# Two graph layers on one core: the head's weight work and the order of the queues are changed, and d = x - n moves from GpSimd to VectorE

## The chip, the cores and the metric

One NeuronCore of a Trainium2 chip runs the whole kernel. The metric is the device time of one execution in microseconds (us). The engines are named as in the profile: PE (TensorE), DVE (VectorE), ACT (ScalarE), POOL (GpSimd) and SP (SyncE, used for DMA). A difference of about 1% is what a measurement of this kernel can tell.

## What is computed

32 graphs of 256 nodes with 128 features go through two layers, each with a residual and a layer norm behind it:

```
xc   = relu(bn2(conv17(relu(bn1(conv1(x))))) + x)          # over the nodes, 17 taps
s    = x @ w_se.T + b_se;  A = exp(-|s_n - s_m|^2) * adj
xn   = A @ relu(x @ w_msg.T + b_msg)
r, z = sigmoid(gates of [xc, xn] and x)
n    = tanh(gi_n + r * gh_n)
x1   = layernorm(x + (1 - z) * n + z * x)
out  = layernorm(x1 + relu(((1 + eps) * x1 + adj @ x1) @ W1 + b1) @ W2 + b2)
```

## The kernel before, in words

The 32 graphs are taken in 16 pairs (PAIRS); one pair gives a tile of 128 features by 512 columns. The 17-tap convolution is done for two pairs at a time (a quad, q = i // 2) by evaluation at seven points: plus and minus of 1, 2 and 0.5, called plus(0), minus(0), plus(1) and so on, and infinity. For each point VectorE makes a combination v of the first convolution's result (v_unit_first and v_unit_last for 1, v_other for 2 and 0.5, v_infinite). ACT copies its upper part to v_hi (v_first, L601) and VectorE forms the rest, v_lo (v_second, L855), in groups 0 to 3, of which group 3 is infinity. PE multiplies by the tap combinations (point, L1141 to L1143: three products, hi by hi, hi by lo, lo by hi) and VectorE gathers the results (conv_pair L870, conv_sum L883, conv_out_infinite L891). Nearly every f32 product is such a set of three split products.

Every engine has its own program, a list in an order written out by hand, and engines wait for one another by semaphores. The loop over i = 0 to 15 stands once per engine. In each iteration PE does turn_lr, one point, turn_y (the transpose of yT of the iteration before, L1360), distances, turn_x, another point, turn_adj, x_gates, first_conv, neighbours, aggregate (both L1343), x_reset_gate, gin_hidden, the gates from xn and xc, messages (L1269) and gin_out (L1400). In an even iteration point_infinite stands behind aggregate. In an odd one the points belong to the next quad (ahead), and point_minus(ahead, 1) stands behind x_reset_gate.

On VectorE an iteration begins with state_out(i - 1): L945 and L947 make yT = 4x - (z + 1)d from d = x - n. POOL makes d (L518) from n_t, which ACT's tanh L633 writes. Behind it come the layer norm's statistics, x_lo (L786), conv_pair, mask (L919), adj_diagonal (L926) and the rest of the convolution; new_gate (L937, L940) then makes the input of the tanh, message_out the next messages, and ln2_residual (L987), which waits for gin_out's product (gin_done), ends the iteration.

The head is what runs before the loop and within iteration 0. The weights are turned by PE in ten waves of three or four blocks of 128x128 (turn_wave, L1213); ACT copies the upper part to w_hi (copy_wave, L670) and VectorE forms w_lo (split_wave, L792). The tap combinations of point 1 are made on POOL (L446 to L452), those of 2 and 0.5 on VectorE (L799 to L808). The batch norm's terms pass from VectorE (L1000) to POOL (bn_r, L451) and back (L1002 to L1006).

## Time and profile before

| | |
|---|---|
| median of 3 runs | 475.83 us (472.82 to 476.18) |
| the profiled execution | 472.43 us, span 470.6 us |
| busy: PE, DVE, ACT, POOL | 413.3, 341.1, 265.7, 127.5 us |
| mean granted PE clock | 0.965 of full speed |

The profile is of one execution. Its times are from the start of the span. The busy time of PE is modelled at the ends of products, and an engine that is idle costs nothing where it is not waited for.

### The profile page before, as it was taken

Reading aid. Unit: us, or ns where it says so; the run is one execution under the profiler, and the core shown is the slowest. Engines: PE = TensorE matmul, PEld = TensorE weight load, DVE = VectorE, ACT = ScalarE, POOL = GpSimd, SP = SyncE. Lnnn points to the kernel's source line nnn. Section 1 sums busy time; section 2 is a strip of 40 time slices with the busy share of each in tenths; the row PEclk is TensorE's granted clock in tenths of the full one; section 3 lists DMA queues with packets and bytes.
Section 4 is the critical chain, followed back from the end, with each engine's and each line's share of the span. In section 5 each row is a group of like instructions: output and inputs, shape, how many; then the busy total and the mean of one; then the engine's idle time right before and its main releaser. Section 6 shows DMA issues by size and latency. Waiting matters only on the chain.

```text
span 470.6 us, 7189 instructions
## 1 busy us (share of the span) xinstructions
PE 413.3 (88%) x2464; PEld 363.6 (77%) x2464; DVE 341.1 (72%) x732; ACT 265.7 (56%) x504; POOL 127.5 (27%) x317
## 2 busy tenths in 40 slices
PE   2686778999998999989998999899998998897962
PEld 1576757888977988978978897798897887886742
DVE  4658576779677977788866967797778876665354
ACT  3263336557674767556665767476755655554533
POOL 8314003132231414050504123141405050412133
PEclk9988889999999999999998999999999999898897
DMA  7500200102020202020200102010101010000001
GB/s 210 181 22 2 68 1 22 46 22 68 15 77 2 67 24 68 24 67 24 70 22 24 68 10 81 1 46 22 46 24 45 24 45 24 1 24 0 24 0 45
DMA packets 14921, 19.47 MB, mean 41 GB/s; under 512 B 1011, under 2 KB 10630, under 8 KB 14758
## 3 DMA queue, kind: packets, MB, share of 16 engines
q1 hardware_dynamic: 14590, 17.77, 11.5%
q10 hardware_dynamic: 168, 1.12, 0.7%
q0 software_dynamic: 128, 0.13, 0.4%
q8 instruction: 20, 0.33, 0.3%
q14 instruction: 15, 0.12, 0.1%
HBM read 14.82 MB, written 4.19 MB: 40 GB/s over the span
## 4 chain that ended last, share of the span: by engine, by line
PE 49%; DVE 26%; ACT 14%; issue 6%; POOL 3%; DMA 1%; DVEq 0%; POOLq 0%; ACTq 0%
PE ps L1141 8%; PE ps L1143 8%; PE ps L1142 8%; PE ps L1343 6%; DVE ev L839 3%; PE ps L1400 3%; POOL d L518 2%; PE ps L1299 2%; ACT late L662 2%; PE ps L1310 2%; ACT v_hi L601 2%; DVE yc L883 2%; PE ps L1360 2%; PE ps L1269 2%; DVE v_t L819 2%
## 5 line engine op out<-in xcount | busy, mean ns | idle before, releaser
L1141 PE MATMUL ps<-v_hi,w_hi 128*128 128x256 f32 x272 | 84.8, 312 | 10.3 <-DVE v_lo L855 9.9
L518 POOL TENSOR_TENSOR d<-xT,n_t 128x512 f32<-128x512 f32 x15 | 19.2, 1282 | 231.9 <-ACT n_t L633 231.9
L1142 PE MATMUL ps<-v_lo,w_hi 128*128 128x256 f32 x272 | 79.8, 293 | 0.0
L1143 PE MATMUL ps<-v_hi,w_lo 128*128 128x256 f32 x272 | 79.8, 293 | 0.0
L1141 PEld LDWEIGHTS ps<-v_hi,w_hi 128*128 128x128 f32 x272 | 53.8, 198 | 14.8 <-DVE v_lo L855 8.2
L1142 PEld LDWEIGHTS ps<-v_lo,w_hi 128*128 128x128 f32 x272 | 53.8, 198 | 0.5
L1143 PEld LDWEIGHTS ps<-v_hi,w_lo 128*128 128x128 f32 x272 | 53.8, 198 | 0.0
L883 DVE SCALAR_TENSOR_TENSOR yc<-m_pm,ls,yc 128x512 f32<-128x512 f32 x48 | 39.2, 860 | 0.0
L601 ACT ACTIVATE v_hi<-v_t 128x552 fp32r<-128x552 f32 (+1 forms) x32 | 19.4, 607 | 29.7 <-DVE v_t L821 15.3
L855 DVE TENSOR_TENSOR v_lo<-v_t,v_hi 128x552 fp32r<-128x552 f32 (+1 forms) x32 | 21.1, 659 | 18.9 <-ACT v_hi L601 18.9
L582 ACT ACTIVATE expd<-ps 128x1024 f32<-128x1024 f32 x16 | 16.4, 1025 | 31.6 <-PE ps L1299 31.6
L1400 PE MATMUL ps<-gin,hidden 128*128 128x128 f32 x256 | 31.4, 276 | 0.8 <-ACT hidden L654 0.8
L1343 PE MATMUL ps<-adjT,x 128*128 128x256 f32 x128 | 30.3, 380 | 1.0 <-DVE late L987 1.0
L1400 PEld LDWEIGHTS ps<-gin,hidden 128*128 128x128 f32 x256 | 29.9, 192 | 1.6 <-ACT hidden L654 1.5
L1343 PE MATMUL ps<-amask,msg 128*128 128x256 f32 x128 | 30.6, 382 | 0.0
L490 POOL TENSOR_TENSOR rstd<-var,minus_half 128x8 f32<-128x8 f32 (+2 forms) x20 | 27.9, 1396 | 0.0
L1343 PEld LDWEIGHTS ps<-adjT,x 128*128 128x128 f32 x128 | 24.3, 190 | 4.4 <-issue 1.1
L640 ACT ACTIVATE x<-ps,shift,rstd 128x128 f32<-128x128 f32 x64 | 24.2, 461 | 5.5 <-POOL shift L492 5.5
L1343 PEld LDWEIGHTS ps<-amask,msg 128*128 128x128 f32 x128 | 24.0, 192 | 3.6 <-issue 0.4
L919 DVE TENSOR_TENSOR amask<-ps,expd 128x1024 f32<-128x1024 f32 x16 | 19.6, 1225 | 9.0 <-PE ps L1310 8.8
L488 POOL TENSOR_TENSOR neg_mean<-mean,minus_half 128x8 f32<-128x8 f32 (+2 forms) x20 | 4.0, 202 | 79.4 <-DVE var L971 79.4
L662 ACT ACTIVATE late<-late,shift,rstd 128x128 f32<-128x128 f32 x60 | 24.6, 484 | 1.0 <-POOL shift L492 1.0
(179 smaller groups left out, 1090.8 us busy)
## 6 DMA issues: line engine op xcount, KB each, us to landing
adj_nat<-in_adj_dram SPq DMA_DIRECT2D x16, 512.0 KB, 3.2
x_nat<-in_x_dram SPq DMA_DIRECT2D x16, 256.0 KB, 2.6
out_dram<-late SPq DMA_DIRECT2D x15, 256.0 KB, 2.1
late<-in_L_gnn_conv_w_dram ACTq DMA_DIRECT2D x1, 1088.0 KB, 5.6
ih_nat<-in_L_gnn_w_ih_dram SPq DMA_DIRECT2D x1, 384.0 KB, 9.8
gin<-in_L_gnn_W_dram SPq DMA_DIRECT2D x2, 128.0 KB, 7.1
out_dram<-late SPq DMA_DIRECT2D x2, 128.0 KB, 1.7
hh_nat<-in_L_gnn_w_hh_dram SPq DMA_DIRECT2D x1, 192.0 KB, 9.1
```

The costliest lines, as they stand in the source:

```text
L490: pool.tensor_tensor(rstd[:, slots], var[:, slots], minus_half[:, slots], ALU.pow).then_inc(ln_rstd, 1)
L518: pool.tensor_tensor(d[:], xT[i % T_RING][:], n_t[:], ALU.subtract).then_inc(d_ready, 1)
L601: act.activation(v_hi[:, vs, :], v_t[:, vs, :], ACT.Copy).then_inc(v_hi_ready, 1)
L640: ins = act.activation(x1[:, t, :], ps[:, bank, t * P:(t + 1) * P], ACT.Identity, bias=shift[:, t:t + 1], scale=rstd[:, t:t + 1])
L662: ins = act.activation(out_tile(i)[:, t, :], y2[:, t, :], ACT.Identity, bias=shift[:, TILES + t:TILES + t + 1], scale=rstd[:, TILES + t:TI ...
L855: dve.tensor_tensor(v_lo[:, vs, :], v_t[:, vs, :], v_hi[:, vs, :].bitcast(F32), ALU.subtract)\
L883: ins = dve.scalar_tensor_tensor(sums(q, p1), pm, ls[:, p1, a:a + 1], sums(q, p1), ALU.mult, ALU.add)
L1141: pe.matmul(dst, w_hi[:, block_, :], moving_hi, start=start, stop=False)
L1142: pe.matmul(dst, w_hi[:, block_, :], moving_lo, start=False, stop=False)
L1143: return pe.matmul(dst, w_lo[:, block_, :], moving_hi, start=False, stop=stop)
L1343: ins = pe.matmul(ps[:, bank, k * N:(k + 1) * N], stationary[:, 2 * k + t, :], moving[:, k, t * N:(t + 1) * N], start=(t == 0), stop=(t == 1))
L1400: ins = pe.matmul(ps[:, bank, t * P:(t + 1) * P], hidden[:, h, t * P:(t + 1) * P], gin2[:, h, :], start=(h == 0), stop=(h == 1))
```

## The change

It has three parts. In the head: the tap combinations of point 1 are made on VectorE, those of 0.5 on POOL and ACT; each wave is turned by a plain product with the identity instead of a transpose, PE then adds the negative identity times w_hi to the same bank (subtract_first), and ACT copies what is left to w_lo (copy_rest), in place of VectorE's split_wave; blocks and banks are dealt out anew. In the loop: v_infinite and v_second(., 3) go from the odd iteration to the even one, v_second(ahead, 2) behind message_out, v_second(ahead, 1) ahead of xn_second; on ACT v_first(ahead, 2) stands between the two tanh of the gates, and v_first(., 3) behind xn_first of the even iteration. In state_out: d = x - n is taken on VectorE, directly ahead of L945, and POOL's L518 is gone.

```diff
-        WAVES = [(CV, 0, 4), (GZ, 4, 4), (GR, 8, 4), (GNH, 12, 4), (GZ, 16, 4), (GR, 20, 4), (GZ, 24, 4),
-                 (GR, 28, 4), (A1, 32, 3), (GR, 35, 3)]
+        WAVES = [(CV, 0, 4), (GNH, 4, 4), (GR, 8, 4), (GZ, 12, 4), (GR, 16, 4), (GZ, 20, 4), (GR, 24, 4),
+                 (A1, 28, 4), (GR, 32, 3), (A1, 35, 3)]
...
-            pool.wait_ge(conv2_loaded, 16)
-            pool.tensor_tensor(pool_even, taps[:, :, :, 0], taps[:, :, :, 2], ALU.add).then_inc(pool_taps, 1)
-            pool.tensor_tensor(pool_odd, taps[:, :, :, 1], taps[:, :, :, 3], ALU.add).then_inc(pool_taps, 1)
-            pool.wait_ge(pool_taps, 2)
-            pool.tensor_tensor(u_nat[minus(0)], pool_even, pool_odd, ALU.subtract).then_inc(unit_ready, 1)
             pool.wait_ge(bn_var, 1)
             pool.tensor_tensor(bn_r[:], bn_t[:], minus_half[:, 0:2], ALU.pow).then_inc(bn_rsqrt, 1)
-            pool.tensor_tensor(u_nat[plus(0)], pool_even, pool_odd, ALU.add).then_inc(unit_ready, 1)
+            pool.wait_ge(quarters, 1)
+            pool.tensor_tensor(half_odd, taps[:, :, :, 1], quarter3, ALU.add).then_inc(half_terms, 1)
+            pool.tensor_tensor(half_even, taps[:, :, :, 0], quarter2, ALU.add).then_inc(half_terms, 1)
...
             build_lr(0)
+            pool.wait_ge(half_terms, 2)
+            pool.wait_ge(half_scaled, 1)
+            pool.tensor_tensor(u_nat[minus(2)], half_even, odd_halved, ALU.subtract).then_inc(half_ready, 1)
+            pool.tensor_tensor(u_nat[plus(2)], half_even, odd_halved, ALU.add).then_inc(half_ready, 1)
...
-                if i + 1 < PAIRS:
-                    pool.wait_ge(n_ready, i + 1)
-                    pool.tensor_tensor(d[:], xT[i % T_RING][:], n_t[:], ALU.subtract).then_inc(d_ready, 1)
...
+            def copy_rest(n):
+                bank, first, blocks = WAVES[n]
+                act.wait_ge(w_rest, n + 1)
+                act.activation(w_lo[:, first:first + blocks, :], ps[:, bank, 0:blocks * P], ACT.Copy)\
+                    .then_inc(w_split, 1)
+
+            taps = conv2_nat[:, :, 0:16].rearrange("o i (g b) -> o i g b", b=4)
+            act.wait_ge(conv2_loaded, 16)
+            act.activation(quarter3, taps[:, :, :, 3], ACT.Copy, scale=0.25)
+            act.activation(quarter2, taps[:, :, :, 2], ACT.Copy, scale=0.25).then_inc(quarters, 1)
...
             copy_wave(0)
+            act.wait_ge(half_terms, 1)
+            act.activation(odd_halved, half_odd, ACT.Copy, scale=0.5).then_inc(half_scaled, 1)
...
+                if i == 0:
+                    copy_rest(9)
+                if even:
+                    v_first(q, 3)
...
                 if ahead is not None:
                     copy_minus(ahead, 1)
+                if i == 0:
+                    act.wait_ge(setup_done, 1)
+                reset_gate(i)
+                if ahead is not None:
                     v_first(ahead, 2)
-                    v_first(ahead, 3)
-                if i == 0:
-                    act.wait_ge(setup_done, 1)
-                gates(i)
+                update_gate(i)
...
             def state_out(i):
+                dve.wait_ge(n_ready, i + 1)
+                dve.tensor_tensor(d[:], xT[i % T_RING][:], n_t[:], ALU.subtract).then_inc(d_ready, 1)
                 dve.wait_ge(z_tanh, i + 1)
...
                 if even:
+                    v_infinite(q)
                     conv_sum(q, 1)
...
                     xn_second(i)
+                    v_second(q, 3)
                     conv_sum(q, 2)
...
                     if ahead is not None:
                         v_other(ahead, 1)
+                        v_second(ahead, 1)
                     xn_second(i)
-                    if ahead is not None:
-                        v_second(ahead, 1)
...
                     if ahead is not None:
                         v_other(ahead, 2)
-                        v_second(ahead, 2)
-                        v_infinite(ahead)
-                        v_second(ahead, 3)
                 new_gate(i)
                 if message(i) is not None:
                     message_out(message(i))
+                if ahead is not None:
+                    v_second(ahead, 2)
...
-                    ins = pe.transpose(ps[:, bank, k * P:(k + 1) * P], natural, ident[:])
+                    ins = pe.matmul(ps[:, bank, k * P:(k + 1) * P], natural, ident[:], start=(k == 0), stop=True,
+                                    skip_group_check=True)
                 ins.then_inc(w_turned, 1)
+
+            def subtract_first(n):
+
+                bank, first, blocks = WAVES[n]
+                pe.wait_ge(w_hi_ready, n + 1)
+                pe.matmul(ps[:, bank, 0:blocks * P], neg_ident[:], w_hi[:, first:first + blocks, :],
+                          start=False, stop=True, skip_group_check=True).then_inc(w_rest, 1)
```

Left out of the diff: the new places of the waves, subtractions and copies in the head's lists on PE and ACT, the places of weight_parts and weights_at on VectorE, and the semaphore counts that follow from them.

## Rows read from the trace of the kernel before

**Rows 1.** The page, parts 1 and 5: busy share of PE, and POOL's d.

```profile
PE 413.3 (88%) x2464; PEld 363.6 (77%) x2464; DVE 341.1 (72%) x732; ACT 265.7 (56%) x504; POOL 127.5 (27%) x317
L518 POOL TENSOR_TENSOR d<-xT,n_t 128x512 f32<-128x512 f32 x15 | 19.2, 1282 | 231.9 <-ACT n_t L633 231.9
```

**Rows 2.** Stretches: length; PE, PEld, DVE, ACT, POOL busy (count); granted clock; DMA, GB/s.

```profile
36.00:48.00 12.00, 7.40 (x44) 6.51 (x42) 9.67 (x22) 4.78 (x9) 5.78 (x12) 0.86 0.04 10
...
101.15:125.91 24.76, 24.76 (x158) 22.40 (x159) 20.58 (x44) 15.67 (x29) 6.98 (x17) 1.00 0.15 43
125.91:151.71 25.80, 23.58 (x146) 20.63 (x145) 19.67 (x42) 16.57 (x32) 6.55 (x17) 1.00 0.13 42
151.71:176.46 24.75, 24.75 (x158) 22.39 (x159) 20.57 (x44) 15.68 (x29) 6.98 (x17) 1.00 0.13 43
```

**Rows 3.** The chain, 120 to 176 us: start, length, what.

```profile
163.77 0.12 PE ps L1141
...
172.41 1.78 PE ps L1400 x16
```

**Rows 4.** PE's timeline, an odd iteration: start, length, instruction, [idle before, releaser].

```profile
137.43 0.39 PE L1141 MATMUL ps<-v_hi,w_hi 128*128 128x256 f32 x1 [0.75 <-DVE v_lo L855]
...
139.43 0.47 PE L1390 MATMUL ps<-h_hi,gin_hi 128*128 128x512 f32 x1
...
146.01 1.95 PE L1400 MATMUL ps<-gin,hidden 128*128 128x128 f32 x16
```

**Rows 5.** VectorE's timeline, 120 to 176 us.

```profile
123.68 0.69 DVE L987 TENSOR_TENSOR late<-ps,late 128x512 f32<-128x512 f32 x1 [1.02 <-PE ps L1400]
124.29 0.68 DVE L945 SCALAR_TENSOR_TENSOR d<-z_t,d 128x512 f32<-128x512 f32 x1
125.00 0.69 DVE L947 SCALAR_TENSOR_TENSOR yT<-xT,d 128x512 f32<-128x512 f32 x1
...
138.63 0.69 DVE L980 TENSOR_TENSOR h_lo<-ps,h_hi 128x512 fp32r<-128x512 f32 x1 [1.25 <-ACT h_hi L647]
...
144.12 0.64 DVE L847 SCALAR_TENSOR_TENSOR v_t<-g 128x276 f32<-128x276 f32 x1
...
145.94 0.45 DVE L855 TENSOR_TENSOR v_lo<-v_t,v_hi 128x276 fp32r<-128x276 f32 x1 [0.50 <-ACT v_hi L601]
...
150.24 0.69 DVE L945 SCALAR_TENSOR_TENSOR d<-z_t,d 128x512 f32<-128x512 f32 x1 [0.95 <-POOL d L518]
...
158.19 2.45 DVE L883 SCALAR_TENSOR_TENSOR yc<-m_pm,ls,yc 128x512 f32<-128x512 f32 x2
...
162.71 0.69 DVE L931 TENSOR_TENSOR xn_lo<-ps,xn_hi 128x512 fp32r<-128x512 f32 x1
163.31 1.41 DVE L883 SCALAR_TENSOR_TENSOR yc<-m_pm,ls,yc 128x512 f32<-128x512 f32 x2
```

**Rows 6.** Waits over the span: who for whom, us in total, times, longest.

```profile
DVE d L945 <- POOL d L518: 8.6, 9, 1.6
```

**Rows 7.** POOL's timeline, an even iteration.

```profile
158.41 1.68 POOL L498 TENSOR_TENSOR late<-x,b_row 128x512 f32<-128x512 f32 x1 [0.28 <-ACT x L640]
```

**Rows 8.** VectorE's timeline in the head.

```profile
14.62 1.24 DVE L1002 TENSOR_TENSOR bn_scale<-cols,bn_r 128x2 f32<-128x2 f32 x1 [0.83 <-POOL bn_r L451]
15.90 0.16 DVE L1004 TENSOR_TENSOR bn_t<-cols,bn_scale 128x2 f32<-128x2 f32 x1
...
72.36 0.69 DVE L940 SCALAR_TENSOR_TENSOR u<-u,ps 128x512 f32<-128x512 f32 x1
```

**Rows 9.** PE's timeline in the head.

```profile
49.44 0.55 PE L1141 MATMUL ps<-v_hi,w_hi 128*128 128x256 f32 x1 [2.96 <-DVE v_lo L855]
...
52.58 1.12 PE L1310 MATMUL ps<-ident,adj_nat 128*128 128x128 f32 x8
...
57.45 0.65 PE L1213 MATMUL ps<-ident,late 128*128 128x128 f32 x4
...
71.73 1.06 PE L1269 MATMUL ps<-msgse,xT 128*128 128x132 f32 x8
```

More of the change, by code:

```diff
@@ L166, in build_program @@
         yT = sb("yT", [P, T])
+        quarter2, quarter3, half_even, half_odd, odd_halved = (
+            tile[:].rearrange("o (i g) -> o i g", g=4) for tile in (r_t, z_t, d, n_t, u))
         st = sb("st", [P, 2 * TILES, 6])
@@ L787, in split_x @@
                                   ALU.subtract).then_inc(x_ready, 1)
-            def split_wave(n):
-                bank, first, blocks = WAVES[n]
-                dve.wait_ge(w_hi_ready, n + 1)
-                dve.tensor_tensor(w_lo[:, first:first + blocks, :], ps[:, bank, 0:blocks * P],
-                                  w_hi[:, first:first + blocks, :].bitcast(F32), ALU.subtract).then_inc(w_split, 1)
             def weight_parts(a):
@@ L1007, in _ @@
             split_x(1)
-            split_wave(0)
+            weight_parts(1)
             v_unit_first(0)
@@ L1011, in _ @@
             message_out(0)
-            split_wave(1)
-            split_wave(2)
             v_second(0, 0)
+            weights_at(minus(1))
+            weights_at(plus(1))
             split_x(2)
@@ L1017, in _ @@
             v_other(0, 1)
[L1018 removed]
             v_second(0, 1)
[L1020 removed]
             message_out(1)
             conv_pair(0, 0)
[L1023 to L1025 removed]
+            v_other(0, 2)
             dve.tensor_tensor(b_rz[:], cols[:, BIH:BIH + 2], cols[:, BHH:BHH + 2], ALU.add)
@@ L1033, in _ @@
             dve.tensor_scalar(diag[:], ident[:], eps1[:, 0:1], None, ALU.mult).then_inc(eps_ready, 1)
+            conv_sum(0, 0)
             for i in range(PAIRS):
@@ L1052, in _ @@
                     v_second(0, 2)
-                    v_infinite(0)
                 if even:
@@ L1419, in _ @@
             pe.transpose(ps[:, GZ, P:P + 3], se_nat[:], ident[0:3, 0:3]).then_inc(msgse_turned, 1)
+            pe.wait_ge(ident_ready, 2)
+            subtract_first(0)
             messages(0)
-            pe.wait_ge(unit_ready, 2)
-            turn_wave(1)
-            pe.wait_ge(conv2_loaded, 16)
-            pe.wait_ge(hh_loaded, 16)
+            pe.wait_ge(u_ready, 2)
             pe.wait_ge(h1_ready, 2)
             turn_wave(2)
+            subtract_first(1)
             turn_x(2)
-            pe.wait_ge(u_ready, 1)
-            pe.wait_ge(x_ready, 2)
+            subtract_first(2)
+            point_minus(0, 0)
+            pe.wait_ge(u_ready, 3)
             turn_wave(3)
-            point_minus(0, 0)
             first_conv(2)
-            messages(1)
-            turn_lr(0)
-            point_plus(0, 0)
-            pe.wait_ge(u_ready, 2)
-            pe.wait_ge(w_split, 2)
-            turn_wave(4)
+            subtract_first(3)
+            point_plus(0, 0)
+            pe.wait_ge(u_ready, 4)
+            pe.wait_ge(w_split, 3)
+            turn_wave(4)
+            turn_lr(0)
+            messages(1)
+            subtract_first(4)
             point_minus(0, 1)
+            pe.wait_ge(half_ready, 1)
+            turn_wave(5)
+            subtract_first(5)
             for i in range(PAIRS):
```

147 lines of the change are left out of this document (79 added, 68 removed).

## The prediction

> **What bounds the kernel now.** I read the page's busy shares first: PE is at 88% and no other engine above 72% [rows 1]. The table of stretches splits the repeating part at the transpose of yT (turn_y). An even iteration (151.71 to 176.46) has 24.75 us of PE in 24.75: PE is the bound, and each microsecond by which it is held up is lost. An odd one (125.91 to 151.71) has 23.58 in 25.80 [rows 2]: there PE stands still for 2.2 us, and that is what an edit can win. Where? The chain [rows 3] and the PE timeline [rows 4] give two places. PE waits 0.75 us at 137.43 for v_lo, and gin_out's last product ends at 146.01 + 1.95 = 147.96 while turn_y starts only at 151.71, 3.75 us later. In the even iteration gin_out ends at 172.41 + 1.78 = 174.19 [rows 3] and turn_y starts at 176.46: 2.27 us, which is just the PE work between (turn_lr and a point of 15 products). The late one is VectorE: it forms and splits v of point 2 and of infinity until 145.94 + 0.45 = 146.39 [rows 5] and so starts the new gate late; then it waits for GpSimd's d, 0.95 us before L945. Over the run L945 waits 8.6 us for L518, in 9 of 15 cases [rows 6]; in the other 6, the even iterations, GpSimd had d ready while VectorE did something else. The reader is to see that d is on the path in one kind of iteration and hidden in the other.
>
> **Part 1, d on VectorE.** It takes 15 GpSimd subtractions of 1.28 us away [rows 1] and adds 15 VectorE subtractions of 128x512. None of that shape stands in the trace; the nearest, scalar_tensor_tensor of the same shape, take 0.69 and follow one another by 0.61 to 0.71 [rows 5]. I take 0.72 with the dependence (bounds 0.61 and 0.75; 15 of these are 2 us of range at most, half of it where the path runs). In the queue it stands behind ln2_residual (L987), which waits for gin_done. So the new path after gin_done is 0.04 + 0.61 (L987) + 0.72 (new d) + 0.72 (L945) + 0.74 (L947 and signal) = 2.83 us. In an even iteration it was 0.04 + 0.61 + 0.71 + 0.73 = 2.09, covered by PE's 2.27. Thus each even iteration from 2 to 12 (6 of them) gets 2.83 - 2.27 = 0.56 longer. What is behind d on VectorE: L945, yT, the statistics, and PE's turn_y and distances wait for these. No GpSimd work stands near, so d finds the port free.
>
> **Part 2, order in odd iterations.** v_infinite and v_second(.,3) leave; v_second(ahead,2) goes behind message_out, into a wait (VectorE stands 1.02 us before L987 in the even iteration [rows 5], and the odd one becomes like it). ACT's v_first(ahead,2) fits between the two tanh. Then the gates are no longer late, and turn_y comes at gin_done + 2.83 instead of + 3.75: -0.92. v_second(ahead,1) now ahead of xn_second frees the 0.75 us at 137.43, but PE then meets h_lo: its end, 138.63 + 0.69 = 139.32, moves with turn_y, and gin_hidden started at 139.43 already [rows 4, 5]. So h_lo is ready at 139.86 in a time in which turn_y is 0.54 later; 0.07 of the 0.75 is won, and the wait moves on to gin_hidden. Odd iteration 25.80 -> 24.81: -0.99, five times (3 to 11). Iteration 13 lacks a head, but has the same gap: -0.9. Iteration 1 has no second layer norm ahead of h_lo; there I take no change.
>
> **Part 3, order in even iterations.** v_infinite now stands ahead of conv_sum(q,1), at 158.19. It costs 1.33: begun at 144.12, done at 145.44 (the v_lo at 145.94 has 0.50 idle before it) [rows 5]. GpSimd's add of b2 at 158.41 [rows 7] already holds one VectorE operation up (the two of L883 from 158.19 took 2.45, the next two, from 163.31, 1.41 [rows 5]); it will hold v_infinite's second operation instead: no more loss, no less. So xn_lo starts at 162.71 + 1.39 = 164.10, v_second(q,3) at 164.70, ready 165.15 (0.45 as at 145.94). PE reaches point_infinite at 163.77 [rows 3], where before the data was ready an iteration earlier. PE is in order, so it stands until 165.2: +1.43 in each of 2 to 12. x_reset_gate, gin_hidden and the gates are all queued behind; VectorE's later work (agg_second ready 167.2, xc_lo 169.4) is then just in time. Bounds for this: 0, if VectorE gains what it loses elsewhere, and 2.7, if the add, alone as long as L518 with 1.28, holds up one operation more. In iteration 14 v_unit_first falls away and the delay is covered: 0, and the d costs 0.1 there.
>
> **Part 4, the head.** Ten split_wave leave VectorE (0.6 each); in their place PE does ten subtractions (0.23 as a 512-column product at full clock) and ACT ten copies (0.6 or less). The 38 turned blocks become plain f32 products: four transposes took 0.65, message products of 128x132 took 8 instructions and 1.06 for the same four tiles [rows 9], so +0.4 per wave, +4 us in all. GpSimd's four weight operations at the start become two and two. VectorE is then free of them until bn_r: x_lo(0) would be ready at 10.2 (behind ACT's two new quarter copies), and bn_scale would start at 11.2 in place of 14.62 [rows 8]. It took 1.24 there, where the other operations of 128x2 take 0.16: it stood behind a GpSimd operation. Now two follow one another there (half_odd, half_even), so bn_t should stand too: bn_shift done at 14.0 in place of 16.25, and hs(1) 2.3 us earlier. Worked on through the queues: message products 1 us earlier, point_minus(0,0) 1.9 (v_lo stands behind GpSimd's minus2), point_plus(0,0) 1.5, then ACT's list before the exponential (wave copies, rests, shift) grows, and v_lo for point_minus(0,2), on which PE stood 2.96 us until 49.44 [rows 9], comes at 47.9: -1.4. Behind it the waits for weights and for xn_lo shrink, against longer waves and a later point_infinite; L940 comes at about 69.9 in place of 72.36 [rows 8]. I take -2.5. Bounds: 0 (ACT's list eats all) and -5 (the clock stays at 2.4 GHz: the point from 49.44 to the adjacency transposes at 52.58 took 3.1 us [rows 9], the one from 137.43 to 139.43 took 2.0 [rows 4], so about 1.2; and bn_t does not stand, another 1.2). After it, iteration 0 has no gin_done: d starts with the tanh's end, 0.72 in place of GpSimd's 1.28 [rows 1] and a signal more: -0.7.
>
> The 1.2 us for bn_t can be weighed. The row shows one short operation held for 1.24. The Trainium skill (SBUF - State Buffer, Who interferes with whom) says that a VectorE instruction with two SBUF inputs and a GpSimd instruction reading SBUF exclude one another for the whole instruction; by it bn_t stands and the head gains 2.5, without it 3.7. By that rule the trace agrees at L883 (2.45).
>
> **Sum.** The head -2.5, iteration 0 -0.7, iteration 1 nothing, the even ones 2 to 12 6 x (1.43 + 0.56) = +11.9, the odd ones 3 to 11 5 x 0.99 = -5.0, iteration 13 -0.9, iteration 14 +0.1: together +2.9 us. The profiled execution took 472.4 (span 470.6), so 475.3; the median of the runs, 475.8, lies 3.4 above it and gives 478.7. Of three runs one lies by the profile and two by the median; I forecast 477, between.
>
> **Rivals.**
> 1. *The removed steps win and the late v costs nothing.* For it: L945 does wait for GpSimd's d in 9 cases [rows 6], and VectorE is 72% busy over the span [rows 1]. Against: VectorE is busy 20.57 of 24.75 us in an even iteration [rows 2], its idle lies at the ends (1.02 before L987), and v_infinite is put ahead of everything that PE then needs. Its sum is 2.9 - 6 x 1.43 = -5.7, so 466.7 to 470.1, say 470. Faster.
> 2. *The head gives nothing* because ACT, with 13 instructions more (ten rests, two quarters, one half), becomes last there. Sum 2.9 + 2.5 = +5.4: 477.8 to 481.2, say 481; slower by over 1% as soon as the head gives less than 0.6 (the limit is 4.75). For it: ACT is already waited for at 49.44 (via v_lo). Against: from 36 to 48 us ACT is busy only 4.78 us of 12 [rows 2].
> 3. *The new PE waits let its clock fall.* In the head, where PE waits 3 us at a time, the granted clock is 0.86 on average from 36 to 48 us [rows 2], so part of it runs at 1.2 GHz, and a point then costs 1.2 more. One point in each of 7 pairs: 2.9 + 8.4 = +11.3, so 487. Against: waits of about 1.5 and 0.75 us in every odd iteration now leave the clock at 1.00 [rows 2].
> 4. *The change does less than it says*: VectorE's d is hidden at both ends. Even iterations then lose only 1.43 each: 2.9 - 6 x 0.56 = -0.5, so 472 to 475. Against: the 2.83 are plain queue order. It falls within 1% too.
>
> **Chances.** Forecast with rival 4: 0.50 (0.40 and 0.10). Rival 1, with stronger head gains: 0.15. Rival 2, with somewhat larger delays in even iterations: 0.30. Rival 3: 0.05. About 1% is what a measurement can tell here from no change. So faster 0.15, same 0.50, slower 0.35. The range takes rival 1 in part and rival 2: 471 to 483; the forecast's own is 474 to 481.
>
> **What would show it.** Right: in the stretches, even iterations near 26.7 us and odd ones near 24.8; PE idle of some 1.4 us ahead of point_infinite, released by v_lo; PE idle of 0.5 us before turn_y in both kinds; d directly behind L987 on VectorE; L940 of iteration 0 near 70. Wrong: even iterations still 24.8 (rival 1), L940 at 72 or later (rival 2), PEclk under 1.00 in the repeating part (rival 3). Most at risk are the head's long queue work and the order in which GpSimd's add takes the port.

## The result

| | before | after |
|---|---|---|
| median | 475.7 us (472.8 to 476.2, 4 runs) | 483.7 us (482.7 to 486.4, 4 runs) |
| profiled execution, span | 472.4, 470.6 | 483.3, 481.5 |
| mean granted PE clock | 0.965 | 0.969 |

The ratio is 1.0198, with a 95% interval of 1.0159 to 1.0237: slower by 1.6 to 2.4%. The forecast was 477 with a range to 483.0, so the time lies just outside. It is the side that rival 2 stood for, and beyond its 481.

The page's busy shares of the changed kernel (engine, busy us, share, instructions) answer to [rows 1]:

```profile
PE 422.6 (88%) x2512; PEld 369.4 (77%) x2512; DVE 346.2 (72%) x737; ACT 273.6 (57%) x517; POOL 106.5 (22%) x303
```

GpSimd lost the 15 subtractions and 2 us more. VectorE's sum rose, though ten split_wave left it, and PE has 9.3 us more work. No share tells that 11 us were lost. So I cut both profiled executions at the same event, the start of yT on VectorE (L947 before, L975 after), which stands once in each iteration. From iteration 1 on, each number is the distance from the last such start:

| stretch | before | after | difference | predicted |
|---|---|---|---|---|
| start of the span to yT(0) | 76.01 | 77.94 | +1.93 | -3.2 |
| iteration 1 | 24.40 | 23.94 | -0.46 | 0 |
| even 2 to 12, six | 149.05 (mostly 24.60) | 161.16 (26.84 to 26.87) | +12.11 | +11.9 |
| odd 3 to 11, five | 129.78 (25.95) | 125.49 (25.10) | -4.29 | -5.0 |
| iterations 13 and 14 | 50.33 | 49.21 | -1.12 | -0.8 |
| behind yT(14) | 41.03 | 43.76 | +2.73 | 0 |
| sum | 470.6 | 481.5 | +10.9 | +2.9 |

The iterations 1 to 14 lost 6.2 us where 6.1 were forecast; that this comes out so close is partly luck (see part 3 below). Of the 8.0 us by which the sum is off, 5.1 are in the head and 2.7 behind the loop.

**The loop after.** The table of stretches (length; PE, PEld, DVE, ACT, POOL busy (count); granted clock; DMA, GB/s) for an even, an odd and an even iteration answers to [rows 2]:

```profile
101.88:128.75 26.87, 25.06 (x159) 22.17 (x157) 22.48 (x46) 15.99 (x30) 5.62 (x16) 1.00 0.12 40
128.75:153.85 25.10, 23.79 (x146) 20.76 (x145) 18.84 (x41) 16.39 (x31) 5.25 (x16) 1.00 0.13 43
153.85:180.72 26.87, 25.06 (x159) 22.17 (x157) 22.48 (x47) 15.99 (x30) 5.63 (x16) 1.00 0.12 40
```

An even iteration, in which PE never stood before, now has 1.81 us without PE work. PE's timeline shows where, in the idle that stands in brackets with its releaser; it answers to [rows 4]:

```profile
129.50 0.66 PE L1384 MATMUL ps<-ident,yT 128*128 128x128 f32 x4 [0.64 <-DVE yT L975]
...
154.59 0.66 PE L1384 MATMUL ps<-ident,yT 128*128 128x128 f32 x4 [0.62 <-DVE yT L975]
...
167.84 0.39 PE L1157 MATMUL ps<-v_hi,w_hi 128*128 128x256 f32 x1 [1.19 <-DVE v_lo L881]
```

The 0.62 to 0.64 are VectorE's d (part 1), the 1.19 is the late v of infinity at point_infinite (part 3). VectorE's own timeline of the same even iteration, to be held beside [rows 5], has both causes:

```profile
161.76 1.67 DVE L876 TENSOR_TENSOR v_t<-v_t,g 128x276 f32<-128x276 f32 x1
163.37 1.40 DVE L909 SCALAR_TENSOR_TENSOR yc<-m_pm,ls,yc 128x512 f32<-128x512 f32 x2
...
166.75 0.68 DVE L957 TENSOR_TENSOR xn_lo<-ps,xn_hi 128x512 fp32r<-128x512 f32 x1
167.35 0.43 DVE L881 TENSOR_TENSOR v_lo<-v_t,v_hi 128x276 fp32r<-128x276 f32 x1
...
178.60 0.69 DVE L1015 TENSOR_TENSOR late<-ps,late 128x512 f32<-128x512 f32 x1 [1.02 <-PE ps L1424]
179.21 0.68 DVE L970 TENSOR_TENSOR d<-xT,n_t 128x512 f32<-128x512 f32 x1
179.99 0.69 DVE L973 SCALAR_TENSOR_TENSOR d<-z_t,d 128x512 f32<-128x512 f32 x1
180.72 0.69 DVE L975 SCALAR_TENSOR_TENSOR yT<-xT,d 128x512 f32<-128x512 f32 x1
```

Two things are to be seen. The second operation of v_infinite (L876) was held to 1.67 by GpSimd's add (161.29, 1.60 long), and the two of L909 behind it took 1.40: the hold moved from one to the other and cost nothing new, as part 3 had it. And VectorE stood idle for 1.02 us before L1015, then did d behind it: there was room for d one place earlier.

**The head after.** VectorE's timeline; the first rows answer to [rows 8]:

```profile
11.71 1.50 DVE L1031 TENSOR_TENSOR bn_scale<-cols,bn_r 128x2 f32<-128x2 f32 x1 [0.62 <-POOL bn_r L452]
13.24 1.44 DVE L1033 TENSOR_TENSOR bn_t<-cols,bn_scale 128x2 f32<-128x2 f32 x1
...
74.94 0.69 DVE L966 SCALAR_TENSOR_TENSOR u<-u,ps 128x512 f32<-128x512 f32 x1
```

The head began well: bn_scale at 11.71 in place of 14.62, and the first product of point_minus(0, 0) at 23.28 in place of 27.10. At L966 the lead has turned into 74.94 against 72.36. PE's timeline and ACT's show where it went:

```profile
44.52 2.02 PE L1229 MATMUL ps<-ident,amask 128*128 128x128 f32 x8
46.47 0.74 PE L1323 MATMUL ps<-right,left 24*128 24x256 f32 x4
47.13 0.66 PE L1250 MATMUL ps<-ident,x_nat 128*128 128x128 f32 x4
47.55 0.48 PE L1237 MATMUL ps<-w_hi,neg_ident 128*128 128x512 f32 x1
51.62 0.55 PE L1157 MATMUL ps<-v_hi,w_hi 128*128 128x256 f32 x1 [3.59 <-DVE v_lo L881]
51.96 0.42 PE L1158 MATMUL ps<-v_lo,w_hi 128*128 128x256 f32 x1
```

```profile
46.57 0.60 ACT L677 ACTIVATE w_hi<-ps 128x512 fp32r<-128x512 f32 x1 [3.10 <-PE ps L1229]
47.07 0.71 ACT L567 ACTIVATE yc<-xT,bn_shift 128x512 f32<-128x512 f32 x1
47.68 1.01 ACT L587 ACTIVATE expd<-ps 128x1024 f32<-128x1024 f32 x1
48.58 0.60 ACT L547 ACTIVATE x_hi<-ps 128x512 fp32r<-128x512 f32 x1
49.06 0.61 ACT L548 ACTIVATE xT<-ps 128x512 f32<-128x512 f32 x1
49.54 0.62 ACT L683 ACTIVATE w_lo<-ps 128x512 fp32r<-128x512 f32 x1
50.01 0.69 ACT L606 ACTIVATE v_hi<-v_t 128x552 fp32r<-128x552 f32 x1
```

ACT waits 3.10 us for a wave of turned blocks (2.02 us long where four transposes took 0.65), and only behind six of its operations comes the v_hi for which point_minus(0, 2) stands. VectorE had that v ready since about 40 us. Behind the wait the products of the point take 0.42, where those from 42.67 on, before it, took 0.28 to 0.30.

The groups of PE's lines in the head, by form (out<-in, shape, count | busy us, mean ns):

```profile
L1229 PE MATMUL ps<-ident,hidden 128*128 128x128 f32 x16 | 4.0, 414 | 0.0
L1229 PEld LDWEIGHTS ps<-ident,amask 128*128 128x128 f32 x16 | 3.9, 326 | 0.0
L1229 PEld LDWEIGHTS ps<-ident,late 128*128 128x128 f32 x10 | 2.4, 310 | 0.1
L1229 PEld LDWEIGHTS ps<-ident,hh_nat 128*128 128x128 f32 x6 | 0.8, 194 | 0.0
L1237 PE MATMUL ps<-w_hi,neg_ident 128*128 128x512 f32 x8 | 3.8, 481 | 3.0 <-ACT w_hi L677 3.0
```

The blocks of hidden, expd and amask lie interleaved by four (the view is "o (i g) -> o i g" with g = 4), those of late by 17, those of hh_nat and ih_nat are contiguous. A contiguous block is loaded in 194 ns, an interleaved one in 326.

### The profile page after: what moved, and what is told of

Its sections match the earlier page's. It is cut to its first block, busy times and chain, and to the rows that moved or that the text cites. A ratio compares the mean times of both kernels' runs of the same rounds, so it can differ in the third digit from the quotient of the medians.

```text
span 481.5 us, 7291 instructions
## 1 busy us (share of the span) xinstructions
PE 422.6 (88%) x2512; PEld 369.4 (77%) x2512; DVE 346.2 (72%) x737; ACT 273.6 (57%) x517; POOL 106.5 (22%) x303
## 3 DMA queue, kind: packets, MB, share of 16 engines
q1 hardware_dynamic: 14590, 17.77, 10.9%
q10 hardware_dynamic: 168, 1.12, 0.6%
## 4 chain that ended last, share of the span: by engine, by line
PE 59%; DVE 27%; ACT 7%; issue 4%; DMA 1%; POOL 1%; DVEq 0%; POOLq 0%; ACTq 0%
PE ps L1157 10%; PE ps L1158 9%; PE ps L1159 9%; PE ps L1424 6%; PE ps L1367 6%; PE ps L1293 3%; PE ps L1229 2%; DVE late L1015 2%; PE ps L1334 2%; DVE v_t L876 2%; DVE d L973 2%; DVE yT L975 2%; DVE yc L909 2%; PE ps L1384 2%; PE ps L1323 2%
## 5 line engine op out<-in xcount | busy, mean ns | idle before, releaser
L1157 PE MATMUL ps<-v_hi,w_hi 128*128 128x256 f32 x272 | 82.4, 303 | 15.8 <-DVE v_lo L881 12.3
L1159 PE MATMUL ps<-v_hi,w_lo 128*128 128x256 f32 x272 | 78.4, 288 | 0.0
L1157 PEld LDWEIGHTS ps<-v_hi,w_hi 128*128 128x128 f32 x272 | 52.2, 192 | 22.9 <-DVE v_lo L881 13.9
L1158 PEld LDWEIGHTS ps<-v_lo,w_hi 128*128 128x128 f32 x272 | 52.4, 193 | 0.4
L909 DVE SCALAR_TENSOR_TENSOR yc<-m_pm,ls,yc 128x512 f32<-128x512 f32 x48 | 34.7, 764 | 0.0
L1424 PE MATMUL ps<-gin,hidden 128*128 128x128 f32 x256 | 33.3, 285 | 0.8 <-ACT hidden L661 0.8
L1424 PEld LDWEIGHTS ps<-gin,hidden 128*128 128x128 f32 x256 | 31.6, 200 | 1.8 <-ACT hidden L661 1.7
L1367 PE MATMUL ps<-adjT,x 128*128 128x256 f32 x128 | 31.9, 395 | 1.0 <-DVE late L1015 1.0
L963 DVE SCALAR_TENSOR_TENSOR u<-r_t,ghn 128x512 f32<-128x512 f32 x16 | 11.1, 691 | 27.9 <-ACT r_t L632 27.9
L818 DVE TENSOR_TENSOR x_lo<-ps,x_hi 128x512 fp32r<-128x512 f32 x16 | 11.0, 690 | 20.7 <-ACT xT L548 20.6
L945 DVE TENSOR_TENSOR amask<-ps,expd 128x1024 f32<-128x1024 f32 x16 | 19.6, 1224 | 7.8 <-PE ps L1334 7.6
```

Source lines behind the costliest of these rows:

```text
L909: ins = dve.scalar_tensor_tensor(sums(q, p1), pm, ls[:, p1, a:a + 1], sums(q, p1), ALU.mult, ALU.add)
L945: dve.tensor_tensor(amask[:], ps[:, DA:DB + 1, :], expd[:], ALU.mult).then_inc(amask_ready, 1)
L1157: pe.matmul(dst, w_hi[:, block_, :], moving_hi, start=start, stop=False)
L1158: pe.matmul(dst, w_hi[:, block_, :], moving_lo, start=False, stop=False)
L1159: return pe.matmul(dst, w_lo[:, block_, :], moving_hi, start=False, stop=stop)
L1367: ins = pe.matmul(ps[:, bank, k * N:(k + 1) * N], stationary[:, 2 * k + t, :], moving[:, k, t * N:(t + 1) * N], start=(t == 0), stop=(t == 1))
```

## The experiments

Each kernel starts from the changed one unless another is named. All were timed beside runs of the kernel before; its median in them was 474.6 to 475.6.

| label | median, us | ratio to before (95%) | yT(0) | even, odd | behind yT(14) |
|---|---|---|---|---|---|
| e1_d_pool | 477.2 | 0.9982 to 1.0075 | 79.71 | 26.06, 24.58 | 43.07 |
| e2_vinf_early | 475.1 | 1.0003 to 1.0055 | 79.43 | 25.71, 25.10 | 40.66 |
| e3_layout | 480.5 | 1.0096 to 1.0192 | 75.80 | 26.86, 25.10 | 43.15 |
| e4_d_ahead | 472.8 | 0.9927 to 1.0001 | 78.87 | 26.07, 24.44 | 40.90 |
| e5_d_only | 473.0 | 0.9919 to 0.9973 | 76.72 | 25.40, 25.73 | 40.67 |
| e6_order_only | 475.5 | 0.9957 to 1.0012 | 77.92 | 26.05, 24.59 | 43.54 |
| e7_head_only | 477.9 | 1.0011 to 1.0075 | 80.43 | 24.61, 25.97 | 40.76 |
| e8_head_layout | 474.7 | 0.9945 to 1.0020 | 74.86 | 24.60, 25.99 | 40.75 |
| e9b_all_ahead | 466.0 | 0.9737 to 0.9844 | 78.23 | 24.91, 24.46 | 42.20 |
| e10_best | 461.3 | 0.9667 to 0.9787 | 75.18 | 24.91, 24.45 | 40.68 |
| e11_v_early | 456.7 | 0.9569 to 0.9661 | 69.18 | 24.91, 24.44 | 43.77 |
| e12_v_early_only | 477.8 | 1.0023 to 1.0078 | 74.09 | 26.84, 25.12 | 42.09 |

The iterations repeat to 0.03 us from kernel to kernel where their code is the same (25.10 to 25.12 in after, e2, e3 and e12, 24.58 and 24.59 in e1 and e6), apart from single ones in which the granted clock was lower (part 3 below). The head does not: kernels with the old head (before, e5, e6, e10) reach yT(0) at 76.0, 76.7, 77.9 and 75.2. So a loop term can be read from one profile, a head term of 2 us only from several or from medians.

### d on VectorE: e1, e4, e5

e1 gives GpSimd its subtraction back:

```diff
-                dve.wait_ge(n_ready, i + 1)
-                dve.tensor_tensor(d[:], xT[i % T_RING][:], n_t[:], ALU.subtract).then_inc(d_ready, 1)
+                if i + 1 < PAIRS:
+                    pool.wait_ge(n_ready, i + 1)
+                    pool.tensor_tensor(d[:], xT[i % T_RING][:], n_t[:], ALU.subtract).then_inc(d_ready, 1)
```

> The changed kernel with d = x - n taken on GpSimd again, as before the change; head and order stay changed. Theory (queue order): VectorE's d behind ln2_residual makes turn_y start at gin_done + 2.83 us in every iteration; with d on GpSimd PE's own 2.27 us are last in both kinds. So 12 iterations (2 to 13) get 0.56 us shorter, iteration 0 gets about 0.7 longer: 483.7 - 6 = 477.7 us; even iterations 26.3, odd 24.5. Rival (GpSimd's d was the slower in the odd iterations, so that its return costs 0.6 there): odd ones 25.7, in all about 484.

The even iterations went from 26.87 to 26.06, the odd ones from 25.10 to 24.58, and the median by 6.5 us. Once the gates are in time, d on VectorE costs in both kinds: 0.81 and 0.52.

e5 is the kernel before with d on VectorE and nothing else.

> The kernel before with one change: GpSimd's d goes, VectorE takes it at the head of its state operations (behind the second layer norm's residual). Theory (the queue order of the prediction's part 1): an even iteration gets 0.56 longer (24.6 to about 25.1), an odd one gains by d on VectorE in place of the wait for GpSimd (25.95 to about 25.4), iteration 0 gains 0.7; the sum is about -1, so 473 to 475. Rival (d on VectorE is hidden in even iterations too): even stays 24.6, the sum is -4 to -5, so 470. Rival (d costs in both kinds): even 25.1, odd 26.5, so 479.

Even iterations rose by 0.80 (24.60 to 25.40, expected 25.1), odd ones fell by 0.22 (25.95 to 25.73, expected 25.4). So a pair of iterations is 0.58 longer, and yet the median is 2.6 us below before (ratio 0.9919 to 0.9973). Iteration 14 is 1.26 shorter (24.68 to 23.42): its granted clock is 1.00 in e5 and was 0.93 before. The rest of that gain the profile doesn't show: its execution, 474.9 us, was the longest of the ten. The granted clock of the ten executions of e5 is 0.969 to 0.977, that of the kernel before beside them 0.954 to 0.970, so the gain most likely lies in the clock; this is argued and not shown. What d costs in the loop is plain.

e4 keeps d on VectorE but puts it one place earlier, ahead of ln2_residual, into the idle of 1.02 us (state_minus is the wait for n_t and the subtraction):

```diff
+                if i + 1 < PAIRS:
+                    state_minus(i)
                 if 1 <= i < PAIRS - 1:
                     ln2_residual(i)
```

> The changed kernel with VectorE's d placed ahead of ln2_residual instead of directly ahead of L973. Theory (queue order, not the engine, is what costs): before ln2_residual VectorE stands idle for 1.0 us in even iterations and 0.4 in odd ones, so d is hidden there and turn_y starts at gin_done + 2.27 in even and + 2.3 to 2.5 in odd ones: 12 iterations 0.4 to 0.56 us shorter, 483.7 - 5.5 = 478.2 us. Rival (the subtraction costs its 0.7 us wherever it stands on VectorE): 483.7.

VectorE's timeline of e4, an even and an odd iteration:

```profile
125.80 0.69 DVE L970 TENSOR_TENSOR d<-xT,n_t 128x512 f32<-128x512 f32 x1
126.89 0.69 DVE L1017 TENSOR_TENSOR late<-ps,late 128x512 f32<-128x512 f32 x1 [0.40 <-PE ps L1428]
...
150.73 0.68 DVE L970 TENSOR_TENSOR d<-xT,n_t 128x512 f32<-128x512 f32 x1
151.33 0.68 DVE L1017 TENSOR_TENSOR late<-ps,late 128x512 f32<-128x512 f32 x1
```

d now lies in time that VectorE had free: the even iteration is 0.80 shorter than the changed kernel's and the odd one 0.66. The median fell by 10.9 us, to 472.8, where 478.2 was expected. In the profiles the iterations 1 to 14 account for 9.8 of it (even 4.78, odd 3.30, and 0.67, 0.65 and 0.37 in iterations 1, 13 and 14): I had counted d's cost in the even ones alone. The part behind the loop, 40.90 against 43.76, gives 2.9 more and belongs to the clock (below), and yT(0) takes 0.9 back.

### The late v of infinity: e2, e6

```diff
                     if ahead is not None:
                         v_other(ahead, 2)
+                        v_infinite(ahead)
                 new_gate(i)
...
                 if even:
-                    v_infinite(q)
+                    if q == 0:
+                        v_infinite(q)
                     conv_sum(q, 1)
```

> The changed kernel with v_infinite of quads 1 to 7 taken in the odd iteration again, but behind v_other(ahead, 2) and ahead of new_gate, where the trace of the changed kernel shows VectorE idle for 2.71 us; its copy and its v_second stay in the even iteration. Theory (v is late at point_infinite): VectorE's list before v_second(q,3) gets 1.33 us shorter, PE's wait ahead of point_infinite goes, six even iterations become 1.4 us shorter: 26.9 to 25.5, in all 483.7 - 8.4 = 475.3 us. Rival (PE's wait there moves on to another wait behind, for example h_lo): less than 0.5 us an iteration, 481 or more. Rival 2 (the new gate gets late by the 1.33): odd iterations 26.4, in all 483.

The median fell by 8.6 us, to 475.1, where 475.3 was expected; in the profiles 6.9 of it are in the six even iterations and 3.1 behind the loop. Even 26.87 to 25.71, that is 1.16, the length of the wait of 1.19 that the changed kernel shows; odd unchanged at 25.10. In the changed kernel VectorE has 1.90 us free in the odd iteration before new_gate (the 2.71 of the expectation is iteration 1's), so nothing is pushed back. The rounding on ACT (v_first of group 3) and v_second stayed late, and that did not hurt: what was late was the 1.3 us of v_infinite, not the whole group.

e6 is the kernel before with the new order from iteration 1 on, its own head, and d on GpSimd.

> The kernel before with the new order in the loop alone (from iteration 1 on; its own head, d on GpSimd). Theory: even iterations are held by the late v of infinity, 24.6 to about 26.05; odd ones have the gates in time, 25.95 to about 24.6; with six and six of them that is about 0, and the seventh odd one (13) gives -1: 473 to 475. Rival (the late v costs nothing): even 24.6 and 465. Rival (the late v costs more than the order gives): 478.

26.05 and 24.59: the order loses 1.45 in an even iteration and wins 1.36 in an odd one, and the median is the same as before. Part 3's +1.43 is met to 0.02. Part 2's odd term was right in cause (gates in time), but it is made up of -1.36 by the order and +0.52 by d.

### The head: e7, e3, e8

e7 is the changed kernel with the old loop order and d on GpSimd; only the head is new.

> The changed kernel with the old order in the loop (v of infinity and of point 2 made an iteration ahead, both tanh together) and d on GpSimd, so that only its head is new. Theory (turned blocks as plain f32 products from a strided weight operand cost more than was saved): yT of iteration 0 starts at 78 to 80 in place of 76.0, the loop keeps its 24.6 and 25.95, and the time is 2 to 4 us above before, 477 to 479. Rival (the prediction's part 4, head -2.5): 472. Rival (the head is worth nothing, the loss is all in the loop): 475.

The loop has its old numbers, the median is 477.9, and the interval of the ratio (1.0011 to 1.0075) excludes the -2.5 of part 4. The expectation, 477 to 479, was met.

e3 changes only how the tap combinations of points 1, 2 and 0.5 are stored, so that each 128x128 block is contiguous; what VectorE and GpSimd write is the same in amount:

```diff
-        u_nat = [tile[:, k, :].rearrange("o (i g) -> o i g", g=4) for tile in (hidden, expd, amask) for k in range(2)]
+        u_nat = [tile[:, k, :].rearrange("o (g i) -> o i g", g=4) for tile in (hidden, expd, amask) for k in range(2)]
```

> The changed kernel with the tap combinations u_nat stored so that the 128 columns of one block lie side by side, not 4 elements apart; nothing else changes. Theory (the load of a stationary f32 block with a stride is what makes the turned waves dear: 1.94 us for 8 loads at full clock against 0.83 for 6 with unit stride): the six waves of tap combinations take about 0.9 us each in place of 1.9, 6 us of PE work in the head; the half of it that is on the path is won: L966 of iteration 0 2 to 4 us earlier, 483.7 - 3 = 480.7 us. Rival (a plain f32 product costs this in itself): no change in the waves' time, 483.7. Rival 2 (VectorE and GpSimd write slower with a stride): their eight operations take twice as long and the time stays or grows.

The median fell by 3.3 us, yT(0) by 2.1, the loop not at all. The groups of e3:

```profile
L1229 PE MATMUL ps<-ident,amask 128*128 128x128 f32 x16 | 2.1, 275 | 0.0
L1229 PEld LDWEIGHTS ps<-ident,amask 128*128 128x128 f32 x16 | 2.0, 191 | 0.0
L1229 PEld LDWEIGHTS ps<-ident,late 128*128 128x128 f32 x10 | 2.5, 316 | 0.2
```

The load of a block of amask fell from 326 to 191 ns and its two waves from 4.0 to 2.1 us, while late, which still steps by 17, stayed at 316. Not every contiguous wave was cheap, though: the first one, early in the head, took nearly as long as an interleaved one (2.02), and six contiguous blocks of hh_nat took 1.49 there in place of 0.83. Why is not shown; the profile lists a granted clock of 1.00 for it.

```profile
12.69 1.91 PE L1229 MATMUL ps<-ident,hidden 128*128 128x128 f32 x8
```

So the turning fell from 16.9 to 13.0 us by the groups and not by the 6 that were expected. The writers paid for it too: VectorE's two operations to hidden took 1.04 and 1.05 in place of 0.68, GpSimd's two to amask 2.02 and 1.99 in place of 1.76 and 1.74.

e8 is e7 with the same storage.

> The kernel with only the new head (old order in the loop, d on GpSimd), and the weight operand of the turned blocks stored block by block, so that what PE loads is contiguous. Theory (the strided loads are about 2 us of the head's loss, the rest is ACT's list before v of point 2): against the new head with strided blocks (477.9, yT of iteration 0 at 80.4) about 2 us less: 475 to 476.5, yT near 78. Rival (the strided loads are the whole loss): the prediction's -2.5 against before comes through, 473. Rival (strided loads are beside other waits): 478.

474.7 against 477.9 of e7: 3.2 us again (a little below the expected 475 to 476.5, with yT(0) at 74.86 and not near 78), and the new head is then level with the old one (interval 0.9945 to 1.0020). Over all kernels with the new head, yT(0) starts at 77.9 to 80.4 with interleaved blocks (after, e1, e2, e4, e7) and at 74.9 to 78.2 with contiguous ones (e3, e8, e9b). The two ranges touch, so it is the medians that show it: the strided loads are about 3 us of the head's loss. The expected -2.5 is still not there, and in e3 and e8 PE stands the same 3.59 us before point_minus(0, 2): that wait is not made by the loads.

### ACT's list: e12, e11

e12 is the changed kernel with v of point 2 rounded by ACT before copy_wave(6), and split by VectorE ahead of the loop:

```diff
             copy_rest(5)
+            v_first(0, 2)
             copy_wave(6)
...
                     copy_rest(6)
-                    v_first(0, 2)
```

> The changed kernel with one edit, in its head: ACT rounds v of point 2 before copy_wave(6) and not behind the exponential, and VectorE splits it before the x of iteration 2. The strided blocks, d on VectorE behind the residual and the late v of infinity all stay. Theory (ACT's list and the low clock behind the wait are a loss by themselves): the 3.59 us wait at point_minus(0,2) goes, the products behind it run at full clock, yT of iteration 0 starts at 70 to 73 in place of 77.9 and the loop keeps 26.87 and 25.10: 477 to 479. Rival (the saving came only together with contiguous blocks): yT at 76 to 78 and 482. Rival (the wait goes but the clock falls elsewhere): yT at 74, 480.

The median fell by 5.9 us, to 477.8, as expected, and yT(0) by 3.85, to 74.09, where 70 to 73 was expected. The stretches around the old wait (columns as before), first of the changed kernel, then of e12:

```profile
44.00:48.00 4.00, 4.00 (x23) 3.45 (x21) 0.00 (x0) 1.43 (x3) 0.00 (x0) 1.00 0.00 0
48.00:52.00 4.00, 0.41 (x3) 0.42 (x3) 1.96 (x4) 2.70 (x5) 0.00 (x0) 0.58 0.19 66
52.00:56.00 4.00, 4.00 (x22) 4.00 (x22) 0.13 (x1) 0.38 (x1) 0.00 (x0) 0.56 0.02 6
```

```profile
44.00:48.00 4.00, 4.00 (x24) 3.91 (x24) 0.73 (x1) 1.32 (x3) 0.00 (x0) 1.00 0.00 0
48.00:52.00 4.00, 4.00 (x31) 3.75 (x31) 0.69 (x2) 3.58 (x6) 0.00 (x0) 1.00 0.24 66
52.00:56.00 4.00, 4.00 (x21) 3.68 (x21) 3.97 (x8) 1.56 (x3) 0.00 (x0) 1.00 0.44 137
```

The idle is gone, and with it the granted clock of 0.58 and 0.56 (near the lower level, 1.2 of 2.4 GHz) in these stretches. So the wait costs its 3.59 us and more. That yT(0) moved by 3.85 only has a reason that the edit did not make: e12's head was late before it came to the edit. The second wave of amask starts at 44.52 in the changed kernel and here at

```profile
46.13 2.02 PE L1228 MATMUL ps<-ident,amask 128*128 128x128 f32 x8
```

which is 1.61 later. From that wave to yT(0) it is 33.42 us in the changed kernel and 27.96 in e12: 5.5 us less, near the median's 5.9. Of the 5.5 us between the two profiled spans, 3.85 are in the head and 1.67 behind the loop.

e9b joins the three repairs of e2, e3 and e4; e11 adds e12's.

> The changed kernel with three repairs: v of infinity made an iteration earlier (before the new gate of the odd iteration), d taken ahead of the second layer norm's residual, and the nat weights stored so that each block is contiguous. Theory (the three losses are separate): even iterations 26.85 to 24.8 or 24.9, odd 25.10 to 24.4, yT of iteration 0 near 76: from 483.7 by -12 for the even, -5 for the odd and -2 to -3 for the head, so 463 to 465. Rival (v of infinity in the odd iteration delays the gates again): odd 25.5 and 470. Rival (head and loop losses overlap): 472.

24.91 and 24.46. The loop's losses add up exactly: 26.87 - 1.16 - 0.80 = 24.91. The odd iterations come to 25.10 - 0.66 = 24.44. So the two losses of the loop are separate, as the theory had it. For the head this profile doesn't show it: yT(0) came at 78.23, where about 76 was expected, and the median, 466.0, lies just above the expected 463 to 465.

> The kernel with the three repairs (466.0; yT of iteration 0 at 78.2) and one more: v of point 2 in the head is rounded by ACT before copy_wave(6), not behind the wave copy, the shift, the exponential and two copies of x, and split by VectorE before the x of iteration 2. Theory (ACT's list is the cause of the 3.59 us wait at point_minus(0,2)): that wait shrinks to under 1 us, the exponential and the adjacency come a little later, and the head is 2 to 3 us shorter: 463 to 464. Rival (the adjacency chain behind the exponential holds the head anyway): 466.

456.7, 3.9% below the kernel before: the best of all. The head moved by 9.05 us between these two profiles, far more than the expected 2 to 3. About 3.6 of it is the wait. The rest is the clock, which is 1.00 in every 4 us from 36 to 72 in e11, while e9b has 0.50 and 0.67 between 48 and 56 and 0.57 from 68 to 72, and 1.8 us that e9b was already behind at 38 us. (From the second wave of amask to yT(0) it is 34.18 us in e9b and 26.98 in e11.) Of the 9.3 us in the medians I can ascribe only these parts, not each one's size.

### Without the new head: e10

e10 is the kernel before with its own head, the new loop order, v_infinite of e2 and d of e4.

> The kernel before with its own head, the new order in the loop, v of infinity made an iteration earlier before the new gate, and d on VectorE ahead of the second layer norm's residual. Theory (loop and head are separate): even iterations 24.9, odd 24.45, iteration 1 about 23.3 to 24.4, yT of iteration 0 at 76 to 77: 463 to 465. Rival (the new head is needed for the loop's gain): 468 to 470.

461.3, below the expected 463 to 465. The loop's 24.91 and 24.45 don't need the new head, and against e9b, which has the same loop, the old head was even 4.7 us cheaper in the median. The new head pays with e11's order on ACT, which makes it 4.6 us cheaper than e10. The old head with v of point 2 rounded early was not tried, though it has the same kind of wait, 2.96 us [rows 9].

## Why the prediction was wrong

**What bounds the kernel.** Right. PE's time per iteration is the floor, and even the best kernel has 24.91 and 24.44 with 24.88 and 23.76 of PE in them.

**Part 1, d.** Right in mechanism and place. After gin_done the path is 0.61 + 0.78 + 0.73 on VectorE, where the prediction had 0.61 + 0.72 + 0.72: d itself took 0.68, as bounded, but the next operation starts 0.78 behind it. The cost was 0.80 in an even iteration where 0.56 was forecast. Most of the gap is cover that was not there: the prediction set 2.27 us of PE work against 2.09 of VectorE's path, 0.18 to spare, with turn_y at 176.46. By PE's timeline turn_y starts at 176.31 there, and in the even iteration ahead of it

```profile
125.75 0.66 PE L1360 MATMUL ps<-ident,yT 128*128 128x128 f32 x4
```

which is 0.75 behind the start of yT at 125.00 [rows 5]. It is 0.75 in the changed kernel too, where PE does wait (128.75 and 129.50). Both paths ended together before, so all of d's 0.80 counts. Iteration 0 won 0.65 (from L940 to yT 3.65 before, 3.00 from L966 after), forecast 0.7.

**Part 2, odd iterations.** -0.86 in place of -0.99. The gates do come in time, and turn_y waits for gin_done only. The 0.75 us at point_minus became an idle of 0.62 at gin_hidden (143.16, behind h_lo, which ends at 143.06), as predicted.

**Part 3, even iterations.** Right in mechanism, and the sum hit by luck: 1.19 of idle at point_infinite by v_lo, forecast 1.43; alone on the kernel before it was 1.45. With d (0.80) it made 2.27, forecast 1.99. The total of the six nevertheless hit, because one even iteration of before was 1.48 longer than the others, which my sum didn't know. The stretch of before:

```profile
252.04:278.12 26.08, 25.33 (x151) 22.93 (x152) 19.75 (x43) 15.49 (x29) 6.59 (x17) 0.93 0.12 41
```

Its clock is 0.93: some products at its start, behind turn_y (which had stood for 1.46 us), ran at the lower level. Without that slip the even term would be 13.6, and the forecast 1.7 short. Iteration 14 of before holds a second one: 24.68 us at a clock of 0.93, while e7, with the same loop, has 23.26 at 1.00. Against that the changed kernel's 24.41 is 1.15 longer, and not the 0.1 that was forecast; PE stands 0.72 us for v_lo at point_infinite there (425.78), which part 3 had put at nothing. So without the two slips the iterations 1 to 14 would have lost 9.1 us. The changed kernel has no such slip in its loop. All four kernels with the old order in the loop (before, e5, e7, e8) have one or two of them in the even iterations, the ten with the new order none; that the 1.2 to 1.5 us for which turn_y stands in the old order bring them about is argued here and was not tested.

**Part 4, the head: the step that failed.** Forecast -2.5 at the new gate, measured +2.6, which is 5.1 us of the 8.0. Two terms of it fell.

*"+0.4 per wave, +4 us in all."* An interleaved wave took 2.02 where four transposes took 0.65 at best, +1.4, and there are six such waves (12.0 us in sum, against 5.1 for the same blocks before). Only contiguous ones behaved as I had it: 1.05 in e3, from the second wave on. The kernel before couldn't have shown it, since its transposes of four interleaved blocks took the same 0.65 (at 34.44) as those of late (at 57.45 [rows 9]), and its three contiguous ones 0.49; the step became dear only with the plain product. All of PE's turning came to 16.9 us (the groups of L1229) against 8.0, so +8.9 of work; and the ten subtractions take 4.7 by the groups in place of 2.3. I had priced the wave by the message products [rows 9], whose weights are contiguous, and never asked how the turned blocks lie. Storage alone was worth 3.2 to 3.3 us in two pairs of kernels.

The Trainium skill (SBUF — State Buffer, the box on cachelines in Door 1: The DMA port swizzle) says that an access that crosses to a new 16-byte line pays a penalty, and names 4 f32 as how far one can stride for free; it gives no price. The trace agrees on the penalty, but a step of four elements was not free: 326 ns per block, 310 at 17, 191 to 194 at one. Why PE loads such blocks more slowly is not shown beyond that. ACT's quarter copies, which read with step 17, were slow as well:

```profile
6.40 1.15 ACT L688 ACTIVATE z_t<-late 128x512 f32<-128x512 f32 x1 [1.50 <-DMA late<-in_L_gnn_conv_w_dram]
```

1.15, and 1.13 for the second, in place of the 0.62 of an ACT operation of 128x512 that reads SBUF contiguously (msg<-msg_pre at 38.09).

*"v_lo for point_minus(0,2) comes at 47.9."* It came at 51.5, and the product behind it 2.2 us later than before (51.62 against 49.44) in place of 1.4 earlier: 3.6 of the 5.1 us are there already. Here I wrote that ACT's list before the exponential grows, and then took a gain all the same. Rival 2 named this cause (ACT becomes last there) with its 0.30, and my argument against it was ACT's busy share, 4.78 us of 12. That share was no evidence: in the changed kernel ACT was busy 5.6 of the same 12 us, little more, and 2.70 of 4 us around the wait, but its v_hi stood in the queue behind a copy that waited for a wave. e12 shows it: moving ACT's rounding, and with it VectorE's split, is worth 5.9 us by the medians. The granted clock made the wait dearer still, which is rival 3's price, but the place is an old one: a wait of 2.96 us with a slow point behind it was there before [rows 9]. That is also why the two repairs, 3.3 and 5.9 us, come to more than the 5.1 us that were missed: part of the second was to be had in the kernel before.

The first steps of the part held: bn_scale began at 11.71 (forecast 11.2) and bn_shift was done at 14.88 (14.0). Both bn operations stood behind GpSimd's half_odd and half_even (11.67 and 13.16, 1.5 us each); the prediction's weighing of one or two holds is decided for two.

**Behind the loop.** Nothing was forecast, and +2.7 came. The code is the same, but PE ran at the lower level in the changed kernel. After, two stretches:

```profile
458.00:465.00 7.00, 5.46 (x21) 4.30 (x19) 2.21 (x14) 2.77 (x6) 2.14 (x6) 0.52 0.00 0
465.00:481.50 16.50, 7.29 (x36) 6.11 (x36) 6.00 (x32) 4.97 (x12) 4.94 (x11) 0.71 0.10 32
```

In before the clock was 1.00 from 450 to 456, for the same products. All fourteen profiles agree with this: from 20 to 27 us behind yT(14) the granted clock is 1.00 in the seven whose last part is short, and 0.53 to 0.60 in the seven whose last part is long. This part is 40.7 to 41.0 us in seven of the fourteen profiles and 42.1 to 43.8 in the other seven. Neither the head nor the loop order nor d tells them apart (e2 and e1, e10 and e11 differ), so I ascribe it to none of the parts. It stays open what decides it.

**The rivals.** 1 (the late v costs nothing) fell with e2 and e6. 2 was the right place. 3 fell in the loop, where the clock stayed at 1.00 through the new waits; the low clock stands in the head and behind the loop. 4 (d hidden) fell with e1 and e5. My mistake in the chances was that half of them stood on a term of -2.5 us out of a queue that I had walked through over 40 us, with one of its prices taken from another access pattern.

## What to carry to other kernels

Before a product's cost is taken from another row, compare how the two stationary operands lie in memory: an interleaved f32 block cost 1.7 times as much to load here. When an engine is busy for less than half of a stretch, look at what stands in its queue ahead of the instruction that others wait for; one operation moved past a waiting copy, with the split that follows from it, was worth 5.9 us. And an operation that is moved to another engine should go into a gap that the trace shows there: in the even iterations the same d cost 0.80 behind ln2_residual and nothing ahead of it. A total that agrees with a forecast should be taken apart before it is believed: here two long iterations of the kernel before hid 2.9 us.
